# First expert layer: TensorE's slots written out, expert numbers read inside the products in front

**Profile.** How to read it: one execution, slowest core, us unless ns; L and a number is a source line. 1 busy time by engine, 2 the same in 40 slices (tenths; PEclk the granted TensorE clock), 3 DMA queues, 4 the chain that set the end, 5 groups by cost and what they waited for, 6 DMA issues and landing times. The chain is left out here.

```text
span 1442.6 us, 24286 instructions
## 1 busy us (share of the span) xinstructions
PE 1225.5 (85%) x7069; PEld 984.1 (68%) x7070; DVE 883.6 (61%) x1720; ACT 701.8 (49%) x1519; POOL 576.2 (40%) x577
## 2 busy tenths in 40 slices
PE   5788898247999999989379999999999359999996
PEld 3234354226787878845268888888888249999996
DVE  4775744785555555534268878778875366666663
ACT  2423332014555555533246666666665216655562
POOL 2251100111222222130657888888877443323321
PEclk9998998657999999997689999999999659999999
DMA  5400000511222222230101111111111444333300
GB/s 166 122 1 30 0 29 30 175 44 42 67 65 65 65 65 65 58 103 1 33 19 36 53 56 56 56 56 56 56 41 45 157 141 156 120 109 115 112 14 7
DMA packets 75593, 96.98 MB, mean 67 GB/s; under 512 B 17883, under 2 KB 62555, under 8 KB 75263
## 3 DMA queue, kind: packets, MB, share of 16 engines
q1 hardware_dynamic: 63039, 63.63, 13.5%
q0 software_dynamic: 11648, 32.14, 7.5%
q10 hardware_dynamic: 832, 0.26, 0.1%
HBM read 65.66 MB, written 31.46 MB: 67 GB/s over the span
## 5 line engine op out<-in xcount | busy, mean ns | idle before, releaser
L1184 POOL DMA_INDIRECT a_space<-xn_scratch,r_token x72 | 69.8, 970 | 256.6 <-PE e_x_ps L1200 219.6
L1702 POOL TENSOR_TENSOR a1m_rstd<-a1m_var,a1m_power 128x18 f32<-128x18 f32 x39 | 126.6, 3247 | 70.8 <-DVE a1m_var L2005 70.8
L1804 PE MATMUL a_y_ps<-arena,a1m_eT 128*128 128x256 f32 x640 | 145.0, 382 | 0.0
L1270 ACT ACTIVATE e_h_relu<-e_hT_ps,e_b_now 128x128 f32<-128x128 f32 x288 | 82.1, 368 | 124.7 <-PE e_hT_ps L1228 120.1
L1304 DVE COPY e_h<-e_h_ps 128x512 f32<-128x512 f32 x72 | 49.8, 692 | 139.1 <-PE e_h_ps L1194 135.8
L1804 PEld LDWEIGHTS a_y_ps<-arena,a1m_eT 128*128 128x128 f32 x640 | 120.3, 192 | 15.3
L1690 POOL TENSOR_TENSOR a1m_e_n<-a1m_e,a1m_rsum 128x616 f32<-128x616 f32 (+2 forms) x96 | 108.7, 1159 | 0.2 <-issue 0.2
L2223 POOL DMA_INDIRECT out_dram<-e_y,e_target x40 | 42.9, 1073 | 160.1 <-DVE e_y L2401 160.1
L2245 PE MATMUL e_y_ps<-e_w_hi,e_hT_hi 128*128 128x256 f32 x320 | 91.9, 287 | 12.8 <-DVE e_hT_lo L2382 12.8
L530 ACT ACTIVATE a0m_e<-a_scores_ps,a0m_nmx 128x1024 f32<-128x1024 f32 x40 | 44.6, 1115 | 113.0 <-DVE a0m_nmx L606 113.0
L2382 DVE TENSOR_TENSOR e_hT_lo<-e_h,e_hT_hi 128x320 fp32r<-128x320 f32 x128 | 62.6, 495 | 46.1 <-ACT e_hT_hi L2313 46.1
(11 more groups left out here) (302 smaller groups left out, 3488.2 us busy)
## 6 DMA issues: line engine op xcount, KB each, us to landing
x_sb<-in_L_ffn_w_dram SPq DMA_DIRECT2D x16, 1024.0 KB, 6.6
y_scratch<-a_space SPq DMA_DIRECT2D x72, 128.0 KB, 1.7
arena<-in_L_ffn_W_dram SPq DMA_DIRECT2D x2, 2048.0 KB, 10.5
xn_scratch<-a0m_xn SPq DMA_DIRECT2D x4, 1024.0 KB, 4.5
e_w<-in_L_ffn_W_dram SPq DMA_DIRECT2D x4, 1024.0 KB, 9.1
xm_scratch<-a1m_xn SPq DMA_DIRECT2D x32, 128.0 KB, 1.7
xm_scratch<-x_sb SPq DMA_DIRECT2D x32, 128.0 KB
out_dram<-x_sb SPq DMA_DIRECT2D x32, 128.0 KB
```

The costliest lines, as they stand in the source:

```text
L1184: pool.indirect_dma_start(xg[:, b, :], None, xn_dram, bass.IndirectOffsetOnAxis(ap=r.token[:, t:t + 1], axis=0)).then_inc(gathered[b], 16)
L1270: act.activation(h_relu[:, at], hT_ps[:, b, at], ACT.Relu, bias=b1_now[:, b, j:j + 1]).then_inc(relu_ready, 1)
L1702: pool.tensor_tensor(rstd[:, b, :], var[:, b, :], power[:], ALU.pow).then_inc(rstd_ready, 1)
L1804: last = pe.matmul(y_ps[:, t % 2, 0:D], eT[:, j, :], vwo[:, n, j, :], start=(j == 0), stop=(j == JT - 1))
```

**Timings so far.**

| what | value |
|---|---|
| time, median of 3 runs | 1447.7 us (1446.84 to 1452.31) |
| the profiled execution: its own time, its span | 1444.28 us, 1442.6 us |
| TensorE matmuls busy (PE) | 1225.5 us, 85% of the span |
| VectorE (DVE), ScalarE (ACT), GpSimd (POOL) busy | 61%, 49%, 40% |
| packets of the two instruction queues (q8, q14) | 41 and 33, 0.67 MB and 0.27 MB |
| first and last start of the products of `experts_0` | 318.7 and 619.6 us |

**Task.**

```python
raw_gate = softmax(einsum('btd,de->bte', x, gate))
topk_scores, topk_idx = top_k(raw_gate, 2)
gate_topk = mask * raw_gate / sum(mask * raw_gate)        # mask: one for the two chosen experts
h = relu(einsum('btd,edh->beth', x, W1) + b1)             # 8 experts, 256 -> 512
expert_out = einsum('beth,ehd->betd', h, W2) + b2         # 512 -> 256
out = einsum('bte,betd->btd', gate_topk, expert_out)
```

**Modification.** TensorE's program of `experts_0` has no loop any more: all 72 slots are written out, with constants in the waits. The expert's number for `output` is read after the first three matmuls of `hidden` of the same slot, and the number for the next slot's `hidden` after the first three matmuls of `output`. The order of the matmuls and transposes is what it was, and the other engines' programs are untouched.

```diff
+            def expert_of(at, d):
+                return expert(pe, *at, d) if at is not None and has(*at, d) else None
+
-            def hidden(i, b):
-                e = expert(pe, i, b, 0)
+            def hidden(i, b, e):
                 wait(pe, xT_lo_ready, i, b, 0)
                 wait(pe, h_ready, i, b, -2)
                 for k in range(KC):
+                    if k == 1:
+                        of_output = expert_of((i, b), -2)
                     at = slice(k * P, (k + 1) * P)
...
                 last.then_inc(h_done, 1)
+                return of_output
 
-            def output(i, b):
-                e = expert(pe, i, b, -2)
+            def output(i, b, e, behind):
                 wait(pe, hT_lo_ready, i, b, -2)
                 wait(pe, y_ready, i, b, -4)
                 for j in range(HC):
+                    if j == 1:
+                        of_hidden = expert_of(behind, 0)
                     at = slice(j * P, (j + 1) * P)
...
                 last.then_inc(y_done, 1)
+                return of_hidden
...
-            def slot(i, b):
-                if has(i, b, 0):
-                    hidden(i, b)
-                if has(i, b, -2):
-                    output(i, b)
-                if has(i, b, 0):
-                    turn_h(i, b)
-                if has(i, b, 2):
-                    turn_x(i + 1, b)
+            def slots(pairs):
+                run = [(i, b) for i in pairs for b in range(2)]
+                e = expert_of(run[0], 0)
+                for (i, b), behind in zip(run, run[1:] + [None]):
+                    of_output = expert_of((i, b), -2) if not has(i, b, 0) else hidden(i, b, e)
+                    e = output(i, b, of_output, behind) if has(i, b, -2) else expert_of(behind, 0)
+                    if has(i, b, 0):
+                        turn_h(i, b)
+                    if has(i, b, 2):
+                        turn_x(i + 1, b)
 
             for b in range(2):
                 turn_x(0, b)
-            for b in range(2):
-                slot(0, b)
+            slots([0])
             pe.wait_ge(w2_lo_ready, w.CHUNKS)
-            for b in range(2):
-                slot(1, b)
-            with pe.Fori(2, PAIRS - 1) as i:
-                for b in range(2):
-                    slot(i, b)
-            for i in (PAIRS - 1, PAIRS):
-                for b in range(2):
-                    slot(i, b)
+            slots(range(1, PAIRS + 1))
```

**Estimate beforehand.** The prediction took TensorE to bound the stage: writing out 20 us plus early reads up to 17 us, taken as 66 x 0.45 = 30 us at 3.6 us a slot, giving 1418 us, 8 times in 10 between 1409 and 1434 us.

**After the run.** Run time went down by 2.8%.

The kernel takes 1409.06 us (median of 4 runs, 1408.06 to 1409.58), the kernel before in the same comparison 1448.6 us (1446.84 to 1452.31). The ratio is 0.9723, with a 95% interval of 0.9702 to 0.9744: faster by 37 to 43 us.

The account below looks back on a forecast made before the run.

Parts of the forecast that it names:

- TensorE bounds the stage and the others have room: Looped stretch: PE busy 240 of 255 us; VectorE waits for TensorE 1.92 us a slot, ScalarE 1.66 us.
- no other engine ends the waits at the seam: Seam between slots: weight load idle 0.42 us a slot, matmuls stopped 0.36 us every second slot, due to no other engine.
- written-out code would not starve for instructions: Written-out slots: fetches should keep up; otherwise slots stall to 4.25 us, costing 13 us, 1461 us; chance of slower 0.05.
- the gain of the stage reaches the end of the kernel: Stage's end: it releases the next stage, so the 30 us gain reaches the end of the kernel.
- writing out is worth 0.31 us a slot and the early reads 0.26 us more: Over 66 slots: writing out should give 20 us, reading the numbers early up to 17 us more.
- The slot of 3.74 us: Slot from 338.71 to 342.45, taken as already written out with constant waits and numbers still read in front.
- a slot would take 3.6 us: Slots after the change: 3.6 us each, gaining 66 x 0.45 = 30 us.
- The floor of 3.48 us: Written-out slot of 3.74 us without the 0.26 us at its seam: 3.48 us.
- a stop at the read inside `output`: Read in `output`, among short matmuls: may still stop TensorE for a part; a slot taken as 3.6 us.
- a slot before took 4.05 us: Looped stretch before the change: 63 slots in 255 us, 4.05 us each.
- The stretch of 255 us: Looped part of the stage before the change, counted as 63 slots, with PE busy for 240 us.
- the forecast of 30 us: Whole stage's gain: 66 slots at 0.45 us less each, 30 us.

**Why the prediction was right in direction and short in size.**

The main cause of the gain is the writing out alone. In the loop each pair of slots lost 1.05 us in TensorE's own program; written out, with constant waits and the numbers still read in front, the kernel took 1408.83 us, the same as with the whole change (1409.06 us), a slot took 3.46 and 3.45 us, and the stage 266.3 and 267.1 us in place of 301.1 us. Reading the numbers early gave no time: with the loop kept and the reads moved, the kernel was 1% slower than before.

**That TensorE bounds the stage and the others have room:** right for the stage after the change. A slot fell from 3.98 to 3.45 us, and VectorE and ScalarE still wait for TensorE more than 1.1 us in each. That no other engine ends the waits at the seam was read from the word "issue", and it is not the whole of it: in the loop TensorE's program is held in each slot for a copy of VectorE's, as shown below.

**That written-out code would not starve for instructions:** right. The instruction queue moved 0.28 MB more, and no wait for it shows. The Trainium skill, "Runtime: NRT & Kernel Launch", section "Instruction fetch mechanics", says that the sequencer fetches its program in blocks of 16 KiB through its own queue while it runs, mostly hidden. The trace agrees: 17 more packets, 0.28 MB, and slots at an even 3.45 us. The same section says that a taken branch whose target lies outside the two blocks at hand stalls on a fetch, and names this as one reason to unroll. No run here shows such a stall: the loop without reads turned 33 times at 6.91 us a pair, as fast as written out.

**That the gain of the stage reaches the end of the kernel:** right. Behind the stage the traces have 822.6 us before and 822.4 us after.

**That writing out is worth 0.31 us a slot and the early reads 0.26 us more:** wrong, and this is the step that failed. The slot of 3.74 us was taken for a written-out slot with reads in front. Its start is written out, but its closing seam of 0.40 us is the entry of the loop: the `hidden` behind it is the first of the loop's first iteration, and in the trace before an instruction of the loop's own line, executed once, stands just ahead of that seam:

```profile
L1248 PEldq MOVE  x1: 34/34/34, 341.3 to 341.3; - x1
```

PEldq are the instructions of TensorE's program itself, and line 1248 is the loop's. A seam of the loop was booked as the price of a read in front. With reads in front and everything written out the same slot takes 3.45 us and its seam is 0.13 us, so the split should have been 0.53 us a slot (3.98 to 3.45) for the writing out and nothing for the reads.

**That a slot would take 3.6 us:** too much, and this is the term that made the prediction short. The floor of 3.48 us was nearly right (3.45 us), but 0.12 us was added for a stop at the read inside `output`, and there is none: a kernel without any reads has the same slot. 66 slots at 0.15 us are 10 us.

**That a slot before took 4.05 us:** slightly too much. The stretch of 255 us holds one wait of 2.8 us for VectorE, which is not the loop's, and a little more than 63 slots; the timeline gives 7.96 us a pair, 3.98 us a slot. The two misses partly cancelled: with 3.98 us the same 3.6 us would have given only 25 us. Taken with the true floor, 66 x 0.53 is 35 us, about what the two traces differ by. So the forecast of 30 us was some 4 us short of what the stage gave; the other 5 us of the 39.5 us measured are not explained by the change in any trace, and that 1418 less those 10 us comes near 1409 is partly luck.

**Why the loop lost time:** it takes both a read and the loop. The two columns on the right are counted from the end of VectorE's copy of the hidden values (`e_h`), for which `turn_h` waits, medians between 400 and 500 us:

| TensorE's program in the stage | us a pair | start of the read for `hidden` | start of the next `hidden` |
|---|---|---|---|
| loop, reads in front (before) | 7.96 | 0.53, at the turn 0.76 | 1.49, at the turn 1.70 |
| loop, reads in the middle | 8.16 | not counted | not counted |
| loop, reads at a constant address | 7.84 | 0.39, at the turn 0.76 | 1.35, at the turn 1.73 |
| loop, reads whose value is not used | 7.76 | 0.50, at the turn 0.80 | 1.38, at the turn 1.64 |
| loop of three pairs, away from the turn | 7.6 | 0.38 to 0.53 | 1.33 to 1.49 |
| written out, reads at a register's address | 7.15 | 0.29 | 1.15 |
| written out, reads in front | 6.9 | 0.19 | 1.09 |
| written out, reads in the middle (after) | 6.91 | 1.45 before it | 1.09 |
| loop, no reads | 6.91 | no read | 1.09 |

The pair of 7.6 us is from 442.84 to 450.41 us in the trace of the loop of three pairs. From the start of `hidden` to the end of the copy takes 2.38 us before and 2.36 us after; the slot differs in what follows. Where nothing is in the way that is 1.09 us, which TensorE's remaining matmuls and transposes fill. Where a read in front comes too late for that, the next `hidden` starts 0.84 to 0.97 us behind the read's start; by our estimate from these rows it costs nothing only if it starts within 0.1 to 0.25 us of the copy's end. In the loop it starts later. One slot of the kernel before, the copy's row of the timeline and the rows of two instructions of TensorE's program, the wait (line 1156) and the read (line 1159):

```profile
443.93 0.69 DVE L1304 COPY e_h<-e_h_ps 128x512 f32<-128x512 f32 x1 [2.12 <-PE e_h_ps L1194]
L1156 PEldq ALU_OP  x1: 36/36/36, 444.7 to 444.7; - x1
L1159 PEldq TENSOR_LOAD <-r_expert x1: 298/298/298, 445.2 to 445.2; - x1
```

The copy ends at 444.62 us, the wait starts at 444.66, the read at 445.15, and the next `hidden` at 446.11. In all 25 slots between 400 and 500 us the wait starts 0.04 us behind the copy's end: the loop's waits compare with values worked out in registers, this one stands in the program itself, and the read behind it starts later still. With reads whose value is not used, the program stands still for 1.6 us ahead of that wait in both slots of a pair (446.2 to 447.8 and 449.9 to 451.5 us). Without reads the loop's program is held just as long (0.04 us behind the copy in 29 slots), but the little that follows fits into the 1.09 us. Written out, the weight load of `turn_h` carries this wait, the program goes past it, and the read starts 0.19 us behind the copy's end; from the waits of `turn_h` on to the weight load of `hidden` the program also has 7 instructions of its own in place of 10, counted in one slot of each. How the loss divides between the stop and these extra register instructions no run separates.

With reads, the turn adds 0.4 us, and the register address of a read 0.1 us a slot. The Trainium skill, "Advanced Engine Details and Errata", sections "Sequencer Loop" and "Engine Queue Depths", says that the sequencer puts engine instructions into a queue, 64 deep for TensorE, and carries out control instructions itself. The trace agrees in that reads and register instructions run one after another while the matmuls go on; the depth no run here shows.

**What to carry to other kernels.**

A busy engine's "issue" waits at a seam come from its own program; before they are put down to one instruction in that seam, look for the same instruction in a place without the rest, here a read in code that is written out on both sides, and look at the program's own rows, which show here that it was held for another engine's copy. Costs of control work do not add: removing the loop or removing the reads each gave the whole gain (a stage of 266.3 or 267.0 us in place of 301.1), so a split worked out from one seam is worth little until one half is run alone. A slot used as a sample must be checked for which code its last seam belongs to.

**What the hardware showed beyond that.**

Reading a number from memory into a register of TensorE's program takes 0.30 us of that program (the median of 50 reads between 400 and 500 us before the change). It cost nothing visible in straight code, in front of a product (slot 3.46 us) as well as in its middle (3.45 us); in the loop four such reads went with a loss of 0.85 us a pair even when their values were not used. Where nothing is read, a loop's turn cost nothing either (6.91 us a pair), though its compare and branch take 0.21 us of the program (the median of 33). And a read moved into the middle of a product stops it there when the program has no lead: 0.42 us between two matmuls that otherwise start 0.23 us apart.
